# Graph attention with residual layernorm: the first group's masks turned as bytes, loads interleaved, three quads of two row tiles summed inside the prologue

## Chip, core and metric

One core of a Trainium2 chip (trn2) runs the whole program. The metric is device microseconds of one execution. The kernel before has a median of 835.49 us over three runs.

## The reference, cut to what matters

Eight graphs (b) of 2048 nodes with 256 features; `adj` is int32, 2048 x 2048 for each graph.

```python
Wh = jnp.einsum('bnd,od->bno', x, W)
s1, s2 = Wh @ a[:D, 0], Wh @ a[D:, 0]
e = leaky_relu(s1[:, :, None] + s2[:, None, :], 0.2)
e = jnp.where(adj > 0, e, -9e15)
h = jnp.einsum('bij,bjd->bid', softmax(e), Wh)
out = layernorm(x + h)
```

## The kernel before

**Work.** A row tile is 128 nodes, a group is four row tiles (512 rows), and there are 32 groups, so 128 steps `s`, one for each row tile. A quad is the adjacency of one group's 512 rows against 512 columns, 1 MB as int32; a group has four quads, one for every four column tiles. The exponentials of the scores are split into factors: for each node there are `dj`, folded into the values `v`, and two half-precision words, and the weight of a pair is `max(s1r, word) * edge` (`weights`, L885), with `s1r` holding one word of each of the group's 512 rows, spread over all partitions, and `edge` a byte 0 or 1. TensorE then adds `w * v` over 16 column tiles into `acc` (`aggregate`, L502 and L503, one pair of matmuls for a column tile).

**Edges.** `mask_quad` (ScalarE, L646) or `first_mask` (VectorE, L847) turns a quad into bytes 0 or 1 of `mask`. The rows lie on partitions, but the weights need the columns there. So two quads are first merged into codes by VectorE: `fold` (L854) and `pack` (L862) shift and join bytes so that one word holds four edges. TensorE transposes a pair's code into `ps_c` (`code_pair`, L512: two transposes), and VectorE takes the bits out again into `ps_e` (`unpack`, L873 and L876, two instructions for a quad) ahead of that quad's four `weights` instructions.

**Values.** For each column tile `n` TensorE transposes x (`x_tile`, L487), ScalarE copies it (`x_high`, L617), VectorE makes the low half (`x_low`, L778), TensorE multiplies with W (`project`, L494, six matmuls), ScalarE makes `dj`, `qc` and the high half of `v` (`values`, L625 to L630), and VectorE the low half (`value_low`, L787). `xT` and `ps_w` have two buffers each; `x_high(n)` waits for `project(n-1)`, `project(n)` for `value_low(n-2)`. GpSimd forms the words from `qc` four tiles at a time (`four_words`, L404).

**Prologue.** `first_batch` on each engine handles the 16 column tiles of graph 0 and, by lists of `n` written by hand, the first group's four quads: VectorE masks quads 0 and 1 (n = 2, 4), folds and packs, and makes the weights of a quad at n = 5, 8, 12, 15 (`first_quad`); ScalarE masks quads 2 to 6 at n = 5, 8, 12, 14, 15, copies the first `s1r` at n = 5 and stores the words of groups 1 and 2 to memory (`store_row`, L637) at n = 8, 12. SyncE loads such a row back into all partitions as the `s1r` of its group (L340) once it has landed. Quads 4 to 7 belong to group 1.

**Steps.** From step 0 on, each step `s` has on TensorE: at even `s` a `code_pair`, then `x_tile(s+17)`, `project(s+16)` and 16 pairs of `aggregate`; on VectorE: at odd steps `fold` and `pack`, then finishing the row tile of step s-1 (L815 to L828), `unpack` and `weights` of quad s+4, and `value_low(s+16)`; on ScalarE: `upper_half(s-1)`, `x_high(s+17)`, `values(s+16)`, `mask_quad(s+7)` and the normalising of older rows. The `code_pair` at s = 2 is for quads 6 and 7 and waits until quad 5 has been unpacked, which VectorE does in its step 1. Step 4 is the first of group 1.

**The SyncE queue** is in order: x tiles 0 to 3 of 512 KB each (the fourth into `xr[1]`), quads 0 to 3, x of group 4, quads (1,0) to (1,2) each after a mask count, x of group 5, the row for `s1r[1]` after its store (L340), quad (1,3), quad (2,0), the first residual x into `xr[0]` (L352), and so on.

Of the kernel before, what the change touches and what calls it, by code (L numbers as in the profile page):

```python
# [67 lines left out]
def gat_kernel(nc, x, adj, W, a, out):  # L68
# [22 lines left out]
    with ExitStack() as ctx:  # L91
# [21 lines left out]
        xT = sb("xT", [P, 2, 2, KB, P], F16)  # L113
        yb = sb("yb", [P, 2, R, D])
        dj = sb("dj", [P, 2])
        qc = sb("qc", [P, STEPS, 2])
# [47 lines left out]
        mask_ok = sem("mask_ok")  # L164
        folded = sem("folded")
        code_ok = sem("code_ok")
        codeT_ps = sem("codeT_ps")
        edges_ok = sem("edges_ok")
        w_ok = sem("w_ok")
# [76 lines left out]
        edge_words = ps_e[:].bitcast(I32).rearrange("p (k w) -> p k w", k=2)  # L246
        edge_bytes = ps_e[:].bitcast(U8)
        HI, LO = 0, 1

        block = ctx.enter_context(nc.Block())  # L250

# [42 lines left out]
        def _(sp):  # L294
# [21 lines left out]
            def load_x(X):  # L316
# [3 lines left out]
                    sp.wait_ge(xT_ps, (X - (3 if X > 6 else 4)) * 4 + 4)  # L320
                sp.dma_start(home, x_rows(X)).then_inc(signal, 16)

            for X in range(4):
                load_x(X)
            for c in range(4):
                load_quad(0, c, 0)
            load_x(4)
            for c in range(3):
                load_quad(1, c, c + 1)

            def group(b, gp, gpar, par):
                G = b * GN + gp * 2 + gpar
                if G + 6 < GROUPS:
                    load_x(G + 6)
                if -1 <= G < GROUPS - 2:

                    src = s1_dram[bass.ds(G + 2, 1), :].broadcast_to([P, GR])
                    wait(sp, s1_out[gpar], 32 * b + 16 * gp + 32)
                    wait(sp, w_ok, G * 4 + 4)
                    sp.dma_start(s1r[:, gpar], src).then_inc(s1_in[gpar], 16)  # L340

                for c in range(4):
                    X, slot = (G + 2, 3) if c == 0 else (G + 3, c - 1)
                    if X < GROUPS:

                        load_quad(X, slot, G * 4 + c + 8)
                    if c == 1 and G < GROUPS - 1:

                        wait(sp, mean_ok, G * 4)
                        if G < 1:  # L350
                            sp.wait_ge(xT_ps, G * 4 + 16)
                        sp.dma_start(xr[:, (gpar + 1) % 2], x_rows(G + 1)).then_inc(xr_in[(gpar + 1) % 2], 16)  # L352

            group(-1, 1, 1, 1)
            run(group)
# [108 lines left out]
        def _(pe):  # L464
# [25 lines left out]
            def project(i):  # L490

                for kb in range(KB):
                    for xp, wp in PARTS:
                        mm = pe.matmul(ps_w[i][:, 0:PM], xT[:, i, xp, kb, :], wt_hl[:, wp, kb, :],  # L494
                                       start=(kb == 0 and xp + wp == 0), stop=(kb == KB - 1 and wp == 1))
                mm.then_inc(wh_ps, 1)

# [8 lines left out]

            def code_pair(pair, half, unpacked):

                wait(pe, code_ok, pair + 1)
                wait(pe, edges_ok, unpacked)  # L510
                for i in range(2):
                    mm = pe.transpose(ps_c[:, (half * 2 + i) * P:(half * 2 + i + 1) * P],  # L512
                                      code[:, half, i * P:(i + 1) * P].bitcast(F32), ident[:])
                mm.then_inc(codeT_ps, 1)

            def first_batch():

                x_tile(0)
                x_tile(1)
                pe.wait_ge(wt_lo_ok, 1)  # L520
                for n in range(NT):
                    pe.wait_ge(xT_ok, n + 1)
                    if n + 2 <= NT:
                        x_tile(n + 2)
                    wait(pe, lo_ok, n - 1)
                    project(n % 2)
                    if n == 5:

                        pe.wait_ge(words_ok, 1)
                        for i in range(TQ):  # L530
                            mm = pe.transpose(acc[0][:, i * P:(i + 1) * P], words[:, i, 0:1].broadcast_to([P, P]), ident[:])
                        mm.then_inc(row_ps, 1)
                        code_pair(0, 0, 0)
                    if n == 10:
                        code_pair(1, 1, 2)

            first_batch()

            def group(b, gp, gpar, par):
                for c in range(4):  # L540
                    at = At(b, gp, gpar, c, par)
                    s, G, n, m = at.s, at.G, at.s + 16, at.s + 4
                    if at.split and c % 2 == 0 and s > 0:
                        code_pair(G * 2 + 2 + c // 2, c // 2, m)

                    if at.xpose or at.proj:
                        pe.wait_ge(xT_ok, n + 1)
                    if at.xpose:
                        x_tile(n + 1)
                    if at.proj:  # L550

                        pe.wait_ge(lo_ok, n - 1)
                        project(c % 2)
# [48 lines left out]
        def _(act):  # L602
# [10 lines left out]
            def x_high(n):  # L613

                act.wait_ge(xT_ps, n + 1)
                wait(act, wh_ps, n - 1)
                nc.scalar.activation(xT[:, n % 2, 0], ps_x[n % 2][:, 0:KB * P].rearrange("p (k o) -> p k o", k=KB),  # L617
                                     ACT.Copy, scale=XW_SCALE).then_inc(xT_hi_ok, 1)

            def values(n):  # L620
# [19 lines left out]
            def mask_quad(q):  # L640

                slot = q % TQ
                act.wait_ge(adj_in[slot], (q // TQ + 1) * 16)
                wait(act, code_ok, (q - TQ) // 2 + 1)
# [44 lines left out]
            def first_batch():  # L689

                for n in range(NT):
# [57 lines left out]
        def _(dve):  # L749
# [25 lines left out]
            def x_low(n):  # L775

                dve.wait_ge(xT_hi_ok, n + 1)
                nc.vector.scalar_tensor_tensor(out=xT[:, n % 2, 1],  # L778
                                               in0=ps_x[n % 2][:, 0:KB * P].rearrange("p (k o) -> p k o", k=KB),
                                               scalar=XW_SCALE, in1=xT[:, n % 2, 0],  # L780
                                               op0=ALU.mult, op1=ALU.subtract).then_inc(xT_ok, 1)

            def value_low(n):
# [73 lines left out]

            def pack(pair, half):

                wait(dve, folded, pair + 1)  # L860
                wait(dve, codeT_ps, pair - 1)
                nc.vector.scalar_tensor_tensor(out=code[:, half], in0=quarters[:, half, 2],  # L862
                                               scalar=bits[:, 2:3], in1=quarters[:, half, 0],
                                               op0=ALU.logical_shift_left, op1=ALU.bitwise_or).then_inc(code_ok, 1)

            def unpack(c, pair, m):

                wait(dve, codeT_ps, pair + 1)
                wait(dve, w_ok, m)
                for i in range(2):  # L870
                    k = c % 2 * 2 + i
# [7 lines left out]

            def weights(c, m, slot, first):  # L880

                wait(dve, edges_ok, m + 1)
                wait(dve, words_ok, first + c + 1)
                for j in range(TQ):
                    last = nc.vector.scalar_tensor_tensor(out=w[:, slot, c * TQ + j], in0=s1r[:, slot],  # L885
                                                          scalar=words[:, (first + c) * TQ + j, 1:2],
                                                          in1=edge_bytes[:, j * GR:(j + 1) * GR],
                                                          op0=ALU.max, op1=ALU.mult)
                last.then_inc(w_ok, 1)

            def first_quad(q):

                unpack(q, q // 2, q)
                dve.wait_ge(s1_in[0], 16)
                weights(q, q, 0, 0)

            def first_batch():

                for n in range(NT):
                    if n + 2 <= NT:  # L900
                        x_low(n + 2)
                    value_low(n)
                    if n == 2:
                        first_mask(0)
                    if n == 4:
                        first_mask(1)
                        fold(0, 0)
                        pack(0, 0)
                    if n == 9:
                        fold(1, 1)  # L910
                        pack(1, 1)
                    if n == 15:
                        fold(2, 0)
                        pack(2, 0)
                    if n in (5, 8, 12, 15):
                        first_quad((5, 8, 12, 15).index(n))

            first_batch()

# [154 lines left out]
```

## Time and profile before

| quantity | value |
|---|---|
| three runs | 835.3, 835.49, 837.74 us |
| profiled execution, its own time | 836.37 us |
| its span | 834.6 us |
| TensorE busy | 806.4 us, 97% of the span |
| VectorE busy | 758.5 us, 91% |
| ScalarE busy | 627.9 us, 75% |
| GpSimd busy | 195.6 us, 23% |
| granted TensorE clock, mean | 0.99 of full speed |
| memory read / written | 176.16 / 16.84 MB |
| share of TensorE in the chain that ended last | 93% |

The profiled execution's own time is 1.77 us above its span, which runs from the first to the last instruction. The busy share is an average over a short prologue and a long steady stretch; the chain that ended last tells which engine holds the end back and where.

### The profile page before, as it was taken

The numbers are of one execution on the slowest core, as the hardware profiler recorded it, in microseconds if no ns is written. First come the engines' busy times: TensorE is split into PE (matmuls) and PEld (weight loads), VectorE is DVE, ScalarE is ACT, GpSimd is POOL, SyncE is SP. The second block draws the span as 40 slices with busy tenths as digits, with TensorE's granted clock in tenths as the row PEclk, the third lists the DMA queues.
The fourth block names the chain that finished last, engine by engine and source line by source line (L and its number), as shares of the span: only waits on it lengthen the run. The fifth ranks groups of instructions, "written<-read, shape, count | busy, mean of one in ns | idle before, by whom it ended". The sixth has DMA issues, their size and how long they took to land.

```text
span 834.6 us, 16209 instructions
## 1 busy us (share of the span) xinstructions
PE 806.4 (97%) x5266; PEld 524.2 (63%) x5266; DVE 758.5 (91%) x1761; ACT 627.9 (75%) x1158; POOL 195.6 (23%) x741
## 2 busy tenths in 40 slices
PE   6579999999999999999999999999999999999996
PEld 4446666666666666666666666666666666666663
DVE  4789999999999999999999999999999999999972
ACT  4687878878788787787887887877878878777622
POOL 0002222222222222222222222222222222222222
PEclk9799999999999999999999999999999999999999
DMA  9699998888887888988888888878888777788301
GB/s 314 206 222 289 257 256 239 243 265 273 234 237 214 232 269 267 260 216 240 232 254 260 266 235 230 237 233 263 267 249 236 217 236 231 239 263 234 113 24 49
DMA packets 140005, 194.06 MB, mean 233 GB/s; under 512 B 21008, under 2 KB 70416, under 8 KB 139920
## 3 DMA queue, kind: packets, MB, share of 16 engines
q1 hardware_dynamic: 106640, 176.18, 72.3%
q10 hardware_dynamic: 33280, 16.84, 6.9%
q8 instruction: 42, 0.69, 0.4%
q14 instruction: 43, 0.35, 0.2%
HBM read 176.16 MB, written 16.84 MB: 231 GB/s over the span
## 4 chain that ended last, share of the span: by engine, by line
PE 93%; DVE 1%; ACT 0%; issue 0%; POOL 0%; POOLq 0%
PE acc L502 53%; PE acc L503 27%; PE ps_w L494 9%; PE ps_x L487 3%; PE ps_c L512 2%; DVE w L885 0%; ACT yb L680 0%; POOL rs L453 0%; DVE ps_e L876 0%; DVE st L970 0%; DVE z L815 0%; ACT upper L660 0%; POOLq L91 0%; DVE mv L972 0%; POOL ve L447 0%
## 5 line engine op out<-in xcount | busy, mean ns | idle before, releaser
L502 PE MATMUL acc<-v,w 128*128 128x512 f16 x2048 | 672.0, 379 | 0.5 <-DVE w L885 0.5
L503 PE MATMUL acc<-v,w 128*128 128x256 f16 x2048 | 558.1, 272 | 0.0
L885 DVE SCALAR_TENSOR_TENSOR w<-s1r,words,ps_e 128x512 f32<-128x512 f32 x512 | 348.3, 742 | 5.8 <-issue 0.4
L502 PEld LDWEIGHTS acc<-v,w 128*128 128x128 f16 x2048 | 200.2, 98 | 230.0 <-DVE w L885 0.7
L646 ACT ACTIVATE mask<-adj_q,consts 128x2048 uint8<-128x2048 int32 x126 | 326.3, 2590 | 5.0 <-issue 2.5
L503 PEld LDWEIGHTS acc<-v,w 128*128 128x128 f16 x2048 | 200.3, 98 | 23.7
L660 ACT ACTIVATE upper<-acc 128x256 f32<-128x256 f32 x128 | 49.0, 383 | 121.1 <-PE acc L503 121.1
L494 PE MATMUL ps_w<-wt_hl,xT 128*128 128x258 f16 x768 | 111.2, 282 | 4.6 <-DVE v L787 4.4
L434 POOL TENSOR_SCALAR ve<-ssq 128x1 f32<-128x1 f32 x127 | 24.2, 190 | 331.7 <-ACT sq L667 331.7
L876 DVE TENSOR_SCALAR ps_e<-ps_c,bits 128x256 int32<-128x256 int32 x192 | 98.7, 544 | 0.0
L815 DVE TENSOR_TENSOR z<-acc,upper 128x256 f32<-128x256 f32 x128 | 54.2, 423 | 43.4 <-ACT upper L660 40.2
L494 PEld LDWEIGHTS ps_w<-wt_hl,xT 128*128 128x128 f16 x768 | 76.8, 101 | 16.5 <-DVE xT L778 3.9
L667 ACT ACTIVATE sq<-yb,nmu 128x256 f32<-128x256 f32 x127 | 64.2, 506 | 27.5 <-ACT yb L680 16.7
L680 ACT ACTIVATE yb<-yb,nb,rs 128x256 f32<-128x256 f32 x128 | 75.1, 587 | 2.8 <-POOL nb L456 2.8
L438 POOL TENSOR_TENSOR rs<-ve,consts 128x1 f32<-128x1 f32 x127 | 69.6, 548 | 18.7
L787 DVE SCALAR_TENSOR_TENSOR v<-ps_w,dj,v 128x256 f16<-128x256 f32 x128 | 61.1, 478 | 3.6 <-ACT v L630 3.6
L828 DVE SCALAR_TENSOR_TENSOR yb<-z,rd,xr 128x255 f32<-128x255 f32 x128 | 61.5, 481 | 2.6
L427 POOL TENSOR_TENSOR tot<-sums,xr 128x1 f32<-128x1 f32 x127 | 24.1, 190 | 157.0 <-DVE yb L828 156.4
L630 ACT ACTIVATE v<-ps_w,dj 128x256 f16<-128x256 f32 x128 | 60.8, 475 | 0.0
L778 DVE SCALAR_TENSOR_TENSOR xT<-ps_x,xT 128x256 f16<-128x256 f32 x128 | 53.6, 418 | 7.9 <-ACT xT L617 7.2
L617 ACT ACTIVATE xT<-ps_x 128x256 f16<-128x256 f32 x128 | 48.7, 381 | 14.2 <-PE ps_w L494 10.9
L625 ACT ACTIVATE dj<-ps_w,consts 128x1 f32<-128x1 f32 x128 | 33.4, 261 | 27.6 <-PE ps_w L494 27.6
(72 smaller groups left out, 429.2 us busy)
## 6 DMA issues: line engine op xcount, KB each, us to landing
adj_q<-in_adj SPq DMA_DIRECT2D x128, 1024.0 KB, 11.6
xr<-in_x SPq DMA_DIRECT2D x33, 512.0 KB, 14.2
xg<-in_x SPq DMA_DIRECT2D x31, 512.0 KB, 9.2
out_y<-yb ACTq DMA_DIRECT2D x31, 512.0 KB, 13.7
s1r<-s_rows SPq DMA_DIRECT2D x31, 256.0 KB, 9.0
s_rows<-words ACTq DMA_DIRECT2D x31, 2.0 KB, 10.4
out_y<-yb ACTq DMA_DIRECT2D x1, 384.0 KB, 2.8
w_sb<-in_L_gnn_W SPq DMA_DIRECT2D x1, 256.0 KB, 2.8
```

The costliest lines, as they stand in the source:

```text
L438: nc.gpsimd.tensor_tensor(rs[:, i:i + 1], ve[:, slot, row:row + 1], consts[:, 1:2], ALU.pow).then_inc(pool_chain, 1)
L494: mm = pe.matmul(ps_w[i][:, 0:PM], xT[:, i, xp, kb, :], wt_hl[:, wp, kb, :], start=(kb == 0 and xp + wp == 0), stop=(kb == KB - 1 and wp = ...
L502: pe.matmul(acc[c % 2][:], w_half[:, gpar, t, HIGH, rows], vt, start=(t == 0), stop=False)
L503: mm = pe.matmul(acc[c % 2][:, 0:D], w_half[:, gpar, t, LOW, rows], vt[:, 0:D], start=False, stop=(t == NT - 1))
L630: nc.scalar.activation(v[:, n // NT % 2, n % NT, HI], bank[:, NX:NX + D], ACT.Identity, scale=dj[:, i:i + 1]).then_inc(hi_ok, 1)
L646: nc.scalar.activation(bytes_of[:, slot * QC * R:(slot + 1) * QC * R].rearrange("p (j r) -> p r j", r=R), adj_q[:, slot], ACT.Sign, bias=c ...
L667: nc.scalar.activation(sq[:], yb[:, slot, row], ACT.Square, bias=nmu[:, slot, row:row + 1], accum_out=ssq[:, slot, row:row + 1]).then_inc( ...
L680: nc.scalar.activation(yb[:, slot, row], yb[:, slot, row], ACT.Identity, bias=nb[:, i:i + 1], scale=rs[:, i:i + 1]).then_inc(o_ok, 1)
L787: nc.vector.scalar_tensor_tensor(out=vt[:, LO], in0=ps_w[i][:, NX:NX + D], scalar=dj[:, i:i + 1], in1=vt[:, HI], op0=ALU.mult, op1=ALU.sub ...
L828: nc.vector.scalar_tensor_tensor(out=yb[:, self.slot, self.c, 0:D1], in0=z[:, 0:D1], scalar=rd[:, i:i + 1], in1=xr[:, self.slot, self.c, 0 ...
L876: last = nc.vector.tensor_scalar(edge_words[:, i], codeT[:, c // 2], bits[:, k:k + 1], bits[:, 0:1], ALU.logical_shift_right, ALU.bitwise_and)
L885: last = nc.vector.scalar_tensor_tensor(out=w[:, slot, c * TQ + j], in0=s1r[:, slot], scalar=words[:, (first + c) * TQ + j, 1:2], in1=edge ...
```

## The change

It edits only the prologue and what touches it.

- `first_batch` no longer folds, packs, transposes codes and unpacks quads 0 to 3. TensorE transposes the mask bytes themselves, four 128 x 128 tiles for a quad (`first_edges`, at n = 3, 4, 9, 13), into `ps_c` and `ps_e` in turn, and `weights` reads the bytes there. The pair counts of codes and edges start at quad 4.
- VectorE masks quad 0 ahead of the loop and quad 1 at n = 1. The fold and pack of quads 4 and 5 move behind the weights of quad 3.
- `first_sums(q)` adds quad q's four column tiles for row tiles 0 and 1 into both `acc` banks: quad 0 at n = 9, quad 1 at n = 13, quad 2 in step 0. Steps 0 and 1 then add quad 3 alone. `code_pair(2, ...)` stands behind step 0's sums.
- `xT` has three buffers; `x_high(n)` waits for `project(n-2)`.
- ScalarE stores its rows at n = 10 and 13 and masks quads 5 and 6 after the loop, which is also after `values(15)`; `x_high(17)`, in step 0, stays behind them.
- SyncE loads x and quads in turns (x0, quad 0, x1, quad 1, ...), then the first residual, x of group 4, quads (1,0) to (1,3).

```diff
+    XT = 3
+    QD = 4
             for X in range(4):
                 load_x(X)
+                load_quad(0, X, 0)
+            load_residual(0)
+            load_x(4)
             for c in range(4):
-                load_quad(0, c, 0)
-            load_x(4)
-            for c in range(3):
                 load_quad(1, c, c + 1)
...
+            def first_sums(q):
+                pe.wait_ge(w_ok, q + 1)
+                pe.wait_ge(lo_ok, q * TQ + TQ)
+                for c in range(2):
+                    aggregate(c, 0, 0, range(q * TQ, q * TQ + TQ))
+            def first_edges(q):
+                pe.wait_ge(mask_ok, q + 1)
+                wait(pe, w_ok, q - 1)
+                for j in range(TQ):
+                    mm = pe.transpose(first_bank[q % 2][:, j * P:(j + 1) * P],
+                                      mask[:, (q % TQ * TQ + j) * P:(q % TQ * TQ + j + 1) * P], ident[:])
+                mm.then_inc(first_ps, 1)
...
-                    project(n % 2)
+                    project(n)
+                    if n in (9, 13):
+                        first_sums((9, 13).index(n))
+                    if n in (3, 4, 9, 13):
+                        first_edges((3, 4, 9, 13).index(n))
-                        code_pair(0, 0, 0)
-                    if n == 10:
-                        code_pair(1, 1, 2)
...
                     for q in range(4):
-                        if s == 0 and q == 3:
-                            code_pair(2, 0, 4)
+                        if s < 2 and q < 2:
+                            continue
+                        if s == 1 and q == 2:
+                            continue
+                        if s == 0 and q == 2:
+                            first_sums(2)
+                            continue
...
                     mm.then_inc(acc_ps, 1)
+                    if s == 0:
+                        code_pair(2, 0, 4)
...
-                wait(act, wh_ps, n - 1)
+                wait(act, wh_ps, n - XT + 1)
...
-                    if n in (8, 12):
-                        store_row(n // 4 - 1)
-                    if n in (5, 8, 12, 14, 15):
-                        mask_quad((5, 8, 12, 14, 15).index(n) + 2)
+                    if n in (10, 13):
+                        store_row((10, 13).index(n) + 1)
+                    if n in (5, 8, 12):
+                        mask_quad((5, 8, 12).index(n) + 2)
+                mask_quad(5)
+                mask_quad(6)
...
+                first_mask(0)
                 for n in range(NT):
...
-                    if n == 2:
-                        first_mask(0)
-                    if n == 4:
+                    if quad is not None:
+                        first_weights(quad)
+                    if n == 1:
                         first_mask(1)
-                        fold(0, 0)
-                        pack(0, 0)
-                    if n == 9:
-                        fold(1, 1)
-                        pack(1, 1)
-                    if n == 15:
-                        fold(2, 0)
-                        pack(2, 0)
+                fold(2, 0)
+                pack(2, 0)
```

## Rows read from the trace of the kernel before

**Rows 1.** The windows view: prologue and steady stretch, columns as it prints them
```profile
0.00:54.50 54.50, 33.28 (x184) 23.95 (x184) 35.74 (x88) 35.46 (x85) 2.91 (x14) 0.87 0.83 241
...
62.10:834.60 772.50, 765.58 (x5034) 495.63 (x5034) 715.24 (x1657) 587.56 (x1067) 192.15 (x724) 1.00 0.79 231
```

**Rows 2.** The chain that ended last: start us, us, what
```profile
51.74 2.73 DVE w L885 x4
54.52 0.39 PE acc L502
...
62.10 0.41 PE ps_c L512 x2
```

**Rows 3.** The timeline, ScalarE (start us, us, engine, line, operation, idle before)
```profile
16.48 0.38 ACT L617 ACTIVATE xT<-ps_x 128x256 f16<-128x256 f32 x1 [0.23 <-PE ps_w L494]
...
17.75 0.38 ACT L617 ACTIVATE xT<-ps_x 128x256 f16<-128x256 f32 x1 [0.23 <-PE ps_w L494]
...
28.75 2.72 ACTq L637 DMA_DIRECT2D s_rows<-words  x1
31.58 2.56 ACT L646 ACTIVATE mask<-adj_q,consts 128x2048 uint8<-128x2048 int32 x1 [2.35 <-issue]
34.01 0.35 ACT L617 ACTIVATE xT<-ps_x 128x256 f16<-128x256 f32 x1
...
34.92 0.39 ACT L617 ACTIVATE xT<-ps_x 128x256 f16<-128x256 f32 x1
```

**Rows 4.** The timeline, VectorE
```profile
16.68 1.37 DVE L847 TENSOR_SCALAR mask<-adj_q 128x2048 uint8<-128x2048 int32 x1
...
26.38 0.41 DVE L778 SCALAR_TENSOR_TENSOR xT<-ps_x,xT 128x256 f16<-128x256 f32 x1
...
27.11 0.41 DVE L778 SCALAR_TENSOR_TENSOR xT<-ps_x,xT 128x256 f16<-128x256 f32 x1
...
49.47 0.74 DVE L854 SCALAR_TENSOR_TENSOR mask<-mask,bits 128x512 int32<-128x512 int32 x1
...
50.65 1.00 DVE L876 TENSOR_SCALAR ps_e<-ps_c,bits 128x256 int32<-128x256 int32 x2
...
55.74 2.72 DVE L885 SCALAR_TENSOR_TENSOR w<-s1r,words,ps_e 128x512 f32<-128x512 f32 x4
```

**Rows 5.** The timeline, TensorE
```profile
22.11 0.44 PE L512 MATMUL ps_c<-ident,code 128*128 128x128 f32 x2 [2.04 <-DVE code L862]
...
36.78 0.69 PE L512 MATMUL ps_c<-ident,code 128*128 128x128 f32 x2 [6.14 <-DVE code L862]
...
46.57 1.45 PE L494 MATMUL ps_w<-wt_hl,xT 128*128 128x258 f16 x6 [3.64 <-DVE v L787]
...
68.43 0.38 PE L487 MATMUL ps_x<-ident,xg 128*128 128x128 f32 x2
...
69.31 0.38 PE L502 MATMUL acc<-v,w 128*128 128x512 f16 x1
...
69.63 0.38 PE L502 MATMUL acc<-v,w 128*128 128x512 f16 x1
```

**Rows 6.** The windows view, single microseconds near two restarts of TensorE
```profile
26.00:27.00 1.00, 0.15 (x1) 0.15 (x2) 1.00 (x3) 0.95 (x4) 0.26 (x2) 0.99 1.09 395
49.00:50.00 1.00, 1.00 (x6) 0.54 (x5) 0.93 (x2) 1.00 (x2) 0.20 (x1) 0.54 0.95 108
```

**Rows 7.** Landings of the store (L637) and of loads, us from issue
```profile
DMA to landing us min/median/max: 9.3/10.4/14.5
...
s1r<-s_rows SPq DMA_DIRECT2D x1, 256.0 KB, 5.8
...
adj_q<-in_adj SPq DMA_DIRECT2D x1, 1024.0 KB, 11.9
...
s1r<-s_rows SPq DMA_DIRECT2D x3, 256.0 KB, 16.6
...
s1r<-s_rows SPq DMA_DIRECT2D x31, 256.0 KB, 9.0
```

More of the change, by code:

```diff
@@ L166, in gat_kernel @@
         code_ok = sem("code_ok")
+        first_ps = sem("first_ps")
         codeT_ps = sem("codeT_ps")
@@ L248, in gat_kernel @@
         HI, LO = 0, 1
+        first_bank = [ps_c, ps_e]
         block = ctx.enter_context(nc.Block())
@@ L343, in group @@
                     X, slot = (G + 2, 3) if c == 0 else (G + 3, c - 1)
-                    if X < GROUPS:
+                    if 1 < X < GROUPS:
                         load_quad(X, slot, G * 4 + c + 8)
-                    if c == 1 and G < GROUPS - 1:
+                    if c == 1 and 0 <= G < GROUPS - 1:
                         wait(sp, mean_ok, G * 4)
-                        if G < 1:
-                            sp.wait_ge(xT_ps, G * 4 + 16)
-                        sp.dma_start(xr[:, (gpar + 1) % 2], x_rows(G + 1)).then_inc(xr_in[(gpar + 1) % 2], 16)
+                        if G == 0:
+                            sp.wait_ge(xT_ps, NT)
+                        load_residual(G + 1)
             group(-1, 1, 1, 1)
@@ L488, in x_tile, with project @@
                 mm.then_inc(xT_ps, 1)
-            def project(i):
+            def project(n):
+                i = n % 2
                 for kb in range(KB):
                     for xp, wp in PARTS:
-                        mm = pe.matmul(ps_w[i][:, 0:PM], xT[:, i, xp, kb, :], wt_hl[:, wp, kb, :],
+                        mm = pe.matmul(ps_w[i][:, 0:PM], xT[:, n % XT, xp, kb, :], wt_hl[:, wp, kb, :],
                                        start=(kb == 0 and xp + wp == 0), stop=(kb == KB - 1 and wp == 1))
@@ L507, in code_pair @@
             def code_pair(pair, half, unpacked):
-                wait(pe, code_ok, pair + 1)
-                wait(pe, edges_ok, unpacked)
+                if pair == QD // 2:
+                    pe.wait_ge(w_ok, QD - 1)
+                wait(pe, code_ok, pair - QD // 2 + 1)
+                wait(pe, edges_ok, unpacked - QD)
                 for i in range(2):
@@ L643, in mask_quad @@
                 act.wait_ge(adj_in[slot], (q // TQ + 1) * 16)
-                wait(act, code_ok, (q - TQ) // 2 + 1)
+                if q < QD + TQ:
+                    wait(act, first_ps, q - TQ + 1)
+                else:
+                    act.wait_ge(code_ok, (q - TQ - QD) // 2 + 1)
                 act.wait_ge(mask_ok, q)
@@ L858, in pack @@
             def pack(pair, half):
-                wait(dve, folded, pair + 1)
-                wait(dve, codeT_ps, pair - 1)
+                wait(dve, folded, pair + 1 - QD // 2)
+                wait(dve, codeT_ps, pair - 1 - QD // 2)
                 nc.vector.scalar_tensor_tensor(out=code[:, half], in0=quarters[:, half, 2],
@@ L866, in unpack @@
             def unpack(c, pair, m):
-                wait(dve, codeT_ps, pair + 1)
+                wait(dve, codeT_ps, pair + 1 - QD // 2)
                 wait(dve, w_ok, m)
@@ L880, in weights @@
             def weights(c, m, slot, first):
-                wait(dve, edges_ok, m + 1)
+                if m < QD:
+                    wait(dve, first_ps, m + 1)
+                else:
+                    wait(dve, edges_ok, m - QD + 1)
+                edges = first_bank[m % 2][:].bitcast(U8) if m < QD else edge_bytes
                 wait(dve, words_ok, first + c + 1)
@@ L886, in weights, with first_weights @@
                                                           scalar=words[:, (first + c) * TQ + j, 1:2],
-                                                          in1=edge_bytes[:, j * GR:(j + 1) * GR],
+                                                          in1=edges[:, j * GR:(j + 1) * GR],
                                                           op0=ALU.max, op1=ALU.mult)
                 last.then_inc(w_ok, 1)
-            def first_quad(q):
-                unpack(q, q // 2, q)
+            def first_weights(q):
                 dve.wait_ge(s1_in[0], 16)
@@ L897, in first_batch @@
             def first_batch():
+                first_mask(0)
                 for n in range(NT):
+                    quad = (5, 8, 12, 15).index(n) if n in (5, 8, 12, 15) else None
                     if n + 2 <= NT:
```

14 lines of the change are left out of this document (7 added, 7 removed).

## The prediction, made before the changed kernel ran

> **What bounds the kernel now.** I read the windows first: from 62.10 us to the end TensorE is busy 765.58 of 772.50 us at a granted clock of 1.00, while in the first 54.5 us it works 33.28 us and the mean clock is 0.87 [rows 1]. Nothing in the steady stretch is edited, except for a third `xT` buffer, which can't speed up a full TensorE. So the change can only move the moment from which TensorE runs without a gap. The chain says where that is: VectorE's weights of quad 3 (51.74 to 54.47, called T below) release the sums at 54.52, and from the `code_pair` of step 2 at 62.10 on the chain is TensorE alone [rows 2]. That `code_pair` waits for VectorE's unpack of quad 5. It is my yardstick: whatever is early or late there moves the end by as much, provided that TensorE then runs on at full speed.
>
> **Prices.** ScalarE takes 0.91 us for a column tile back to back (34.01 to 34.92) and 1.27 us where it also waits for TensorE (16.48 to 17.75); a mask costs it 2.43 us (31.58 to 34.01); the first store held it 2.72 us [rows 3]. VectorE: first mask 1.37, a tile 0.73 (26.38 to 27.11), fold and pack 1.18 (49.47 to 50.65), unpack 1.0, weights of a quad 2.64 without the last drain [rows 4]. TensorE at full clock: transposes and projection of a tile 0.88 (68.43 to 69.31), a pair of sums 0.325 (69.31 to 69.63) [rows 5].
>
> **What the change removes and adds.** VectorE loses four unpacks (4.0 us) and two folds with packs (2.4 us). TensorE loses two code pairs (4 transposes) and gets 16 transposes at about 0.11 us each, net +1.3 us beside the other engines. Its sums are the same number; 24 pairs (7.8 us) are made ahead of quad 3's weights, where before 12 pairs were (hidden too) and 12 stood in step 1. So step 1 gets 3.9 us shorter on TensorE. Does that pay? No, not by itself: before, step 2's `code_pair` already began only as VectorE finished quad 5's unpack, so TensorE will simply wait longer there. The yardstick is VectorE's time for quad 5, and that hangs on the start of quad 4's weights (55.74 before; 6.36 us later TensorE goes on) [rows 2, 4].
>
> **The prologue's new length.** ScalarE carries it. Tile 5's values ended at 20.7 before; I take 19.7, since the mask of quad 0 (1.37 us) moves into a hole ahead of the loop, and the byte transposes give back about 0.4. Then: copy of `s1r` 0.5; three masks 7.3 instead of five ahead of the last weights; the first store 2.72 again, for it is again the first of its queue, and 0.4 as an estimate for the second (bounds for both together: next to nothing and 5.4), 3.1; ten tiles, between 0.91 and 1.27 each, I take 1.1 = 11.0; and 1.2 us where the sums of quad 0 with quad 2's edges (2.6 + 0.4) outlast the mask of tile 8 that covers most of them. The sums at tile 13 lie beside the mask of tile 12 and the weights of quad 2. 19.7 + 0.5 + 7.3 + 3.1 + 11.0 + 1.2 = 42.8 us. VectorE adds 0.4 and 2.7: T is about 45.9, against 54.47. The stall of 6.14 us, in which TensorE waited for the code of quads 2 and 3, is gone, as is the one of 3.64 us behind two masks [rows 3, 5].
>
> **What is late next.** Three things are wanted for quad 4's weights.
> - Masks of quads 5 and 6 now come after tile 15, and `x_high(17)` is queued behind both: 42.8 + 4.9 + 0.3 = 48.0; `x_low(17)` 48.4 (VectorE waits 1 us for it, its fold and pack being done by 47.1); unpack to 49.4.
> - The row for `s1r[1]`: the store moves from tile 8 to tile 10, by the sum above at 19.7 + 0.5 + 4.9 + 5.5 + 1.2 = 31.8. The store of before took 10.3 us (page median 10.4) and the load 5.8: 47.9 [rows 7]. I take the 5.8, as the queue is as empty then as it was before. SyncE's quads (2,0) on are behind this row, as they were before.
> - The residual, late before, is loaded early now; it costs nothing.
>
> So quad 4's weights start at 49.4. I add 0.6: half of what it costs if the gap on TensorE behind the long store issue (2 us, as the 2.04 us gap before 22.11 was) puts tiles 12 and 13 at the lower clock. 50.0 + 6.36 = 56.4: the yardstick comes 5.7 us early.
>
> **The clock.** Step 1 on TensorE waits for `x_low(17)` (49.0 with the 0.6), then has 0.9 + 1.3 us of work, so from 51.2 to 56.4 there is nothing to do. After idle times of 2.04, 6.14 and 3.64 us it started again at half clock, 1.2 instead of 2.4 GHz: from 22.11 until just before 26.85 (0.99 granted in that microsecond), and from 46.57 to the end of the 49 to 50 window (0.54), that is 3.3 us with 1.45 us for six matmuls [rows 5, 6]. Before, TensorE hardly paused ahead of 62.10, so this is new: 3.3 us at half speed lose 1.65 us, in a place where TensorE is the bound. Bounds: nothing, and 3.9 us at half clock (22.11 to 26.0), about 2.0. I take 1.65. The Trainium skill (TensorE: Matmul & The Clock Gate, section Part 1: The HAM clock gate) has the monitor run free of the kernel's start, so that the same pause may or may not cost; by a pause that costs nothing the sum would be 5.7 us, by the rows 4.05 us.
>
> **Sum.** 5.7 - 1.65 = 4.05 us. The profiled execution took 836.37 us (span 834.6), so 832.3; the median of the runs lies 0.88 below that execution, so the forecast is 831.4 us.
>
> **The rivals.**
> 1. *The clock stays up, or the prologue is shorter.* For it: one pause of three may fall well, and 1.1 us for a tile could be 0.91 (1.9 us less), the store's 2.72 could be 0.38. Then the `s1r` row is the bound at 47.9: 54.3, 7.8 early at best; with 1.65 lost 6.2, with 5.7 and no loss 5.7. I take 6.3: 829.2 us. Chance 0.25.
> 2. *The row for `s1r[1]` at its usual pace.* Page medians, 10.4 and 9.0, put it at 51.2, and at 51.8 if tiles 6 to 10 take 0.6 more [rows 7]: up to 1.8 us later than the forecast, gain 2.3, 833.2 us. A late quad (2,0) or (2,1), whose masks are needed for step 3's fold, costs about the same (the first quad behind the row took 11.9 us before, so it lands at about 54.5, is masked at 57.1, and step 2 on VectorE, at 58.8, needs ScalarE free of it: 1.7 us to spare). Chance 0.20.
> 3. *The other side: the row lands late enough to make it slower.* VectorE stands at quad 4's weights, and every later thing is behind it. The point: the gain is gone when these start after 55.74 - 1.65 = 54.1, thus if store and load together take over 22.3 us. The slowest store is 14.5 and the three early loads have a median of 16.6: 31.1 us, start at 62.9, which is 8.8 beyond the point: 844.3 us [rows 7]. For it: the store moved back by two tiles and the only fast load was one into an empty queue. Against it: at 42 us the queue has nothing to move here, for quad (1,3) and x of group 5 are issued 10 us earlier. The `Fixed` cost of a transfer in the skill (DMA: Bandwidth & Descriptors, section Anatomy of one DMA) is 2.0 us; by that the row would never be a bound and the chance nil, but the rows show 10.3. Chance 0.05.
> 4. *The sums run at half clock.* If TensorE is at 1.2 GHz through tiles 9 to 15, three `first_sums` cost 5.2 instead of 2.6 each, and two of them and half of the third are then uncovered: 6.5 later than 831.4, 837.9 us. Against it: with two quads' bytes turned at tiles 3 and 4 its gaps are shorter than before. Chance 0.04.
>
> **How the numbers follow.** Forecast 0.46, rivals 0.25, 0.20, 0.05 and 0.04. A change of 0.3% (2.5 us) is what a measurement here can tell, so faster means under 833.0. The forecast is on that side but for 0.02, rival 1 wholly, rival 2 by 0.08: 0.77. Same: 0.02 + 0.12 + 0.01 = 0.15. Slower: rivals 3 and 4 but for 0.01: 0.08. The range reaches from 827.8 (7.7 early and no loss, the row as bound) to 834.3 (rival 2 with both delays, some 1 us more).
>
> **What would show it.** In the changed profile: no L873 or L876 ahead of quad 4's, weights of quad 3 ending at 44 to 48, a second wait of VectorE ahead of quad 4's unpack for ScalarE's `xT`; a pause of TensorE of 4 to 6 us ahead of step 2's `code_pair`, at 55 to 58; a granted clock of 0.5 behind it for about 3 us, and 1.00 later. The steady stretch from there should have 772.5 us plus the clock's loss. The forecast is wrong if weights of quad 4 wait for the `s1r` load, if TensorE pauses again in steps 2 to 6 (then VectorE or the masks became the bound), or if the sums at tiles 9 and 13 take over 3 us each.

## The result and the profile after

The changed kernel has a median of 831.18 us (829.82 to 832.77, five runs) against 835.49 us; the ratio is 0.9947, 95% interval 0.9927 to 0.9966, so 4.3 us or 0.5% faster. The forecast was 831.4 us. Its profiled execution took 832.77 us, with a span of 831.0 us (before 836.37 and 834.6). In spans the gain is 3.6 us, and all of the following is in spans unless it says median. Three executions of the variants below took 958, 2861 and 4857 us, far above all others of their kernels, and are left out of every median and ratio.

First the windows view of the changed kernel, cut at the `code_pair` of step 2 (the yardstick of the prediction) and where the clock rises again. Columns: stretch, its length, busy time of TensorE, of its weight loads, of VectorE, ScalarE and GpSimd (instructions in brackets), granted clock, DMA share, GB/s.

```profile
56.14:60.90 4.76, 4.76 (x19) 2.96 (x20) 4.72 (x12) 3.17 (x8) 1.21 (x5) 0.50 1.05 112
60.90:831.00 770.10, 763.20 (x5017) 493.50 (x5015) 711.19 (x1646) 584.59 (x1060) 190.36 (x720) 1.00 0.78 231
```

The yardstick is at 56.14 instead of 62.10, 5.96 us early. From there on the kernel takes 4.76 + 770.10 = 774.86 us, against 772.50 before [rows 1]: 2.36 us are given back. 4.76 us at half speed are 2.38. The two terms account for the 3.6.

The chain that ended last, from tile 10 to step 2 (start, us, what; the hand-over rows of VectorE's step 1 between are left out):

```profile
31.44 12.04 DMA s_rows<-words
...
43.49 6.26 DMA s1r<-s_rows
...
49.77 2.72 DVE w L929 x4
52.50 0.40 DVE v L827
52.89 0.66 DVE mask L894
...
55.08 0.93 DVE ps_e L916 x2
...
56.14 0.66 PE ps_c L523 x2
56.80 0.43 PE ps_x L495 x2
57.23 1.29 PE ps_w L503 x6
```

The first two rows are what the reader is to see. Before, the chain that the profile shows began at 51.19 us, was VectorE's until the weights of quad 3 ended and TensorE's from 54.52 on [rows 2], with no transfer in it; now it goes through memory, for 18.3 us: the store of 512 words of group 1 and the load that spreads them.

The timeline of VectorE in the changed kernel (start, duration, line, operation; in brackets the idle time before it and what ended it):

```profile
9.93 1.37 DVE L887 TENSOR_SCALAR mask<-adj_q 128x2048 uint8<-128x2048 int32 x1
...
20.27 2.72 DVE L929 SCALAR_TENSOR_TENSOR w<-s1r,words,ps_c 128x512 f32<-128x512 f32 x4
...
40.26 2.71 DVE L929 SCALAR_TENSOR_TENSOR w<-s1r,words,ps_e 128x512 f32<-128x512 f32 x4
42.89 0.74 DVE L894 SCALAR_TENSOR_TENSOR mask<-mask,bits 128x512 int32<-128x512 int32 x1
43.67 0.48 DVE L902 SCALAR_TENSOR_TENSOR code<-mask,bits 128x256 int32<-128x256 int32 x1
45.27 0.42 DVE L818 SCALAR_TENSOR_TENSOR xT<-ps_x,xT 128x256 f16<-128x256 f32 x1 [1.12 <-ACT xT L652]
45.61 0.48 DVE L913 TENSOR_SCALAR ps_e<-ps_c,bits 128x256 int32<-128x256 int32 x1
46.00 0.54 DVE L916 TENSOR_SCALAR ps_e<-ps_c,bits 128x256 int32<-128x256 int32 x1
49.77 2.72 DVE L929 SCALAR_TENSOR_TENSOR w<-s1r,words,ps_e 128x512 f32<-128x512 f32 x4 [3.23 <-DMA s1r<-s_rows]
```

Quad 3's weights end at 42.9 (before 54.5), which is 11.6 us earlier, and only half of that reaches the yardstick. Quad 4's unpack ends at 46.5, behind the wait for `xT` that was expected, and its weights then wait for the row.

From the timelines of ScalarE and TensorE, the two rows in which the prediction's prices failed:

```profile
31.44 0.42 ACTq L672 DMA_DIRECT2D s_rows<-words  x1
```

```profile
56.14 0.66 PE L523 MATMUL ps_c<-ident,code 128*128 128x128 f32 x2 [7.99 <-DVE ps_e L916]
```

The first store holds ScalarE's queue 0.42 us, not 2.72 [rows 3], and TensorE pauses 8.0 us, not 5.2.

### The profile page after: what moved, and what is told of

The parts are those of the page before. It is cut to its first block, busy times and chain, and to the rows that moved or that the text cites. A ratio compares the mean times of both kernels' runs of the same rounds, so it can differ in the third digit from the quotient of the medians.

```text
span 831.0 us, 16216 instructions
## 1 busy us (share of the span) xinstructions
PE 805.3 (97%) x5278; PEld 523.8 (63%) x5278; DVE 753.0 (91%) x1749; ACT 628.1 (76%) x1158; POOL 194.4 (23%) x741
## 4 chain that ended last, share of the span: by engine, by line
PE 94%; DMA 3%; DVE 1%; ACT 1%; issue 0%; POOL 0%; SPq 0%; POOLq 0%; ACTq 0%; DVEq 0%
PE acc L511 53%; PE acc L512 27%; PE ps_w L503 10%; PE ps_x L495 3%; PE ps_c L523 2%; DMA s_rows<-words 1%; DMA s1r<-s_rows 1%; DVE w L929 0%; DMA a_sb<-in_L_gnn_a 0%; ACT mask L684 0%; PE acc L482 0%; DVE v L827 0%; DVE mask L887 0%; PE acc L477 0%; ACT dj L660 0%
## 5 line engine op out<-in xcount | busy, mean ns | idle before, releaser
L929 DVE SCALAR_TENSOR_TENSOR w<-s1r,words,ps_e 128x512 f32<-128x512 f32 x504 | 342.8, 742 | 8.2 <-DMA s1r<-s_rows 3.2
L503 PE MATMUL ps_w<-wt_hl,xT 128*128 128x258 f16 x768 | 108.5, 278 | 1.2 <-DVE v L827 1.1
L916 DVE TENSOR_SCALAR ps_e<-ps_c,bits 128x256 int32<-128x256 int32 x186 | 95.7, 545 | 0.0
L495 PE MATMUL ps_x<-ident,xg 128*128 128x128 f32 x248 | 49.2, 282 | 5.7 <-DVE xT L818 3.6
## 6 DMA issues: line engine op xcount, KB each, us to landing
out_y<-yb ACTq DMA_DIRECT2D x31, 512.0 KB, 13.3
```

Source lines behind the costliest of these rows:

```text
L503: mm = pe.matmul(ps_w[i][:, 0:PM], xT[:, n % XT, xp, kb, :], wt_hl[:, wp, kb, :], start=(kb == 0 and xp + wp == 0), stop=(kb == KB - 1 and ...
L916: last = nc.vector.tensor_scalar(edge_words[:, i], codeT[:, c // 2], bits[:, k:k + 1], bits[:, 0:1], ALU.logical_shift_right, ALU.bitwise_and)
```

## Experiments

Every profile has its own span; "yardstick" is the start of step 2's `code_pair`, and "rest" is the span less the yardstick. A ratio compares the runs of a kernel with those of the kernel before on the same chip. It is close to a ratio of means, so it differs a little from a quotient of medians. e0 to e3 ran in one group, e9, e4, e5 and b1 on another chip in a second, the last four rows on the first chip in a third; the kernel before had medians of 835.55, 835.28 and 836.40 in them, so across groups the ratios are what can be compared.

| kernel | quad 4's weights start | yardstick | rest | median | ratio, 95% interval |
|---|---|---|---|---|---|
| before | 55.74 | 62.10 | 772.5 | 835.49 | 1 |
| changed (first profile) | 49.77 | 56.14 | 774.9 | 831.18 | 0.9947 (0.9927 to 0.9966) |
| e0_changed | 48.11 | 54.48 | 774.8 | 831.09 | 0.9943 (0.9929 to 0.9958) |
| e1_store8 | 48.90 | 55.27 | 773.8 | 831.95 | 0.9950 (0.9935 to 0.9966) |
| e2_no_sums | 48.26 | 54.62 | 774.2 | 830.74 | 0.9937 (0.9923 to 0.9951) |
| e3_busy_pause | 49.68 | 56.04 | 772.5 | 829.78 | 0.9924 (0.9910 to 0.9938) |
| e9_row_tensor | 47.22 | 53.58 | 774.5 | 829.61 | 0.9928 (0.9915 to 0.9941) |
| e4_two_xT | 49.10 | 55.46 | 774.4 | 831.70 | 0.9957 (0.9943 to 0.9971) |
| e5_loads_before | 48.62 | 54.99 | 774.4 | 833.09 | 0.9969 (0.9958 to 0.9980) |
| b1_moves_only | 55.04 | 64.92 | 774.1 | 840.42 | 1.0056 (1.0039 to 1.0072) |
| b2_moves_residual | 54.61 | 60.97 | 774.9 | 837.60 | 1.0005 (0.9984 to 1.0025) |
| e13_residual_late | 47.87 | 58.29 | 774.4 | 835.23 | 0.9972 (0.9953 to 0.9991) |
| e11_row_xhigh_busy | 47.08 | 53.44 | 774.1 | 828.61 | 0.9891 (0.9863 to 0.9918) |
| e12_row_xhigh_nosums | 45.94 | 52.31 | 774.3 | 828.34 | 0.9891 (0.9865 to 0.9918) |

**The changed kernel again**, on one chip with the next three.

> The changed kernel again, beside the others on one chip: about 831 us, ratio to the kernel before 0.993 to 0.997. Both theories expect quad 4's weights at 49 to 51 us (waiting for the s1r load) and the code_pair of step 2 at 55.5 to 57 us.

Median 831.09. Here the row landed at 48.1 and the yardstick is at 54.48, a microsecond below the range expected, as are quad 4's weights. The two profiles of one kernel differ by 1.7 us in the row's landing and by 1.7 us in the span, 829.3 against 831.0: between these two, the landing of the row is the whole difference. Whether it also makes the spread of the other runs is not shown.

**The row stored two tiles earlier.**

```diff
-                    if n in (10, 13):
-                        store_row((10, 13).index(n) + 1)
+                    if n in (8, 13):
+                        store_row((8, 13).index(n) + 1)
```

> The first row is stored at tile 8 instead of tile 10, some 5 us earlier. Theory A (the way of the row, store and then load, is what quad 4's weights wait for): they start as soon as the unpack is done, at 46.5 to 47.5, so 2.5 to 3.3 us earlier; code_pair of step 2 at 52.9 to 54, and the time falls by 2 to 3.5 us to 828 to 829 (the clock's loss may change by 1 us either way). Theory B (the store only lands some 7 us after the loads have drained at 36.5 us, whenever it is issued): the row lands no earlier than 48.5, and the time falls by under 1.2 us.

Median 831.95, no gain: the outcome of theory B, but not for its reason. The chain that ended last shows why:

```profile
25.94 13.11 DMA s_rows<-words
...
39.06 9.81 DMA s1r<-s_rows
...
48.90 2.72 DVE w L929 x4
```

The store is issued 5.5 us earlier than in the first profile and lands 4.4 us earlier, but the load of the row then takes 9.8 us instead of 6.3. The store's issue now held ScalarE 2.74 us, as in the kernel before, and with it the mask of quad 3 and the load of quad (1,3) behind that mask (issued at 31.40 instead of 28.94). That load and the x tile behind it stand ahead of the row in the queue; that they slow it is the likely reason for the 9.8 us, not a tested one. The longer hold has a second effect: VectorE's unpack of quad 4 ends at 48.0 instead of 46.5, so even a row that landed at once would have brought only the 0.9 us that VectorE still waits for it. An issue price of 0.4 or 2.7 us goes with the moment: 2.7 at 25.9 here and at 28.75 before, 0.4 from 29.9 on in all others. What sets it stays open.

**The sums taken out of the prologue.**

```diff
-                    if n in (9, 13):
-                        first_sums((9, 13).index(n))
...
-                        if s < 2 and q < 2:
-                            continue
-                        if s == 1 and q == 2:
-                            continue
-                        if s == 0 and q == 2:
-                            first_sums(2)
-                            continue
```

> first_sums is left out and steps 0 and 1 add all four quads again. Theory A (TensorE's 3.9 us less in step 1 only lengthen its pause, and the sums at tile 9 delay the store): code_pair of step 2 no later than with the sums, at 54.5 to 56.2; the pause before it 2 to 4 us instead of 8; time 829 to 831.5, so the same or up to 2 us faster. Theory B (the early sums are the gain): 3 to 4 us slower than the changed kernel, 834 to 835.5.

Median 830.74, no slower than with them. Theory A holds: the pause ahead of the yardstick shrinks from 5.94 (e0_changed) to 4.14 us and the yardstick stays at 54.6. Quad 3's weights begin at 38.69 instead of 40.64, so the sums even cost the prologue 2 us, which the wait for the row hides in turn. So without them step 1 has 3.9 us more to do, begins 2 us earlier, and takes the other 2 us out of the pause. The clock still falls behind this shorter pause (0.50 granted from 56 to 58 us): the rest is only 0.6 us shorter.

**TensorE kept busy in its pause.** At the end of step 1:

```diff
+                    if s == 1:
+                        for _ in range(66):
+                            pe.matmul(ps_x[1][:, 0:D], w_half[:, 0, 0, HIGH, 0:P], v[:, 0, 0, HI], start=True, stop=True)
```

> 66 extra matmuls of 256 columns (7.2 us at full clock) write an unused bank in TensorE's pause after step 1; their results go nowhere. Theory A (the pause costs by the clock): granted clock stays 1.00 in steps 2 and 3, code_pair of step 2 at the same time within 0.5 us, and the time falls by 2 to 2.4 us to about 829. Theory B (the steady stretch has room to take the loss back, through VectorE's slack): the clock stays up and the time stays at 831 within 0.7.

Median 829.78, 1.3 us below e0_changed; in the profile the rest is back at the value of before. The windows of this kernel and of e0_changed from their yardsticks on:

```profile
56.04:828.50 772.46, 765.58 (x5034) 495.62 (x5034) 715.37 (x1657) 587.59 (x1068) 193.48 (x724) 1.00 0.79 232
```

```profile
54.48:829.30 774.82, 767.96 (x5034) 496.69 (x5034) 716.29 (x1657) 590.81 (x1068) 193.31 (x724) 1.00 0.77 232
...
55.00:56.00 1.00, 1.00 (x7) 0.74 (x5) 1.00 (x3) 1.00 (x1) 0.00 (x0) 0.50 1.06 378
```

The busy time of TensorE for the same 5034 matmuls is 765.58 us, to the digit that of before [rows 1], where e0_changed has 767.96 at a clock that starts at 0.50. So the pause costs 2.4 us through the clock. The runs also spread less (829.71 to 830.37). In the profile the row landed 1.6 us later than in e0_changed, and the yardstick with it, so the span fell by 0.8 us only; in the medians the fall is 1.3 us, below the 2 to 2.4 expected. Theory A holds in kind, with its price shown in one profile.

**The row turned on the core.** At tile 8 TensorE transposes the words of group 1 into `acc[1]` and ScalarE copies them to `s1r[1]`; its store and load are gone.

```diff
+                    if n == 8:
+                        pe.wait_ge(words_ok, 2)
+                        for i in range(TQ):
+                            mm = pe.transpose(acc[1][:, i * P:(i + 1) * P], words[:, TQ + i, 0:1].broadcast_to([P, P]), ident[:])
+                        mm.then_inc(row_ps, 1)
...
+                        act.wait_ge(row_ps, 2)
+                        nc.scalar.activation(s1r[:, 1], acc[1][:], ACT.Copy).then_inc(s1_in[1], 16)
```

> s1r[1] is no longer stored and loaded: TensorE turns its words at tile 8 and ScalarE copies them, as for group 0, so store and load of this row are gone. Theory A (the row's way through memory, some 11 to 13 us for the store and 5 to 6 for the load, holds quad 4's weights; issuing it earlier only moved it into the busy queue): quad 4's weights start right after the unpack, at 46.5 to 48, the code_pair of step 2 at 53 to 54.5, and the time is 828 to 829.5, 2 to 3 us below the changed kernel. Theory B (something else in the queue or on ScalarE, such as quad (2,0)'s landing, is as late as the row): under 1 us.

Median 829.61; by the ratios that is 1.3 us less than e0_changed, and the two intervals overlap. VectorE's wait for the row is gone (1.2 us in e0_changed and 3.2 in the first profile), and from 43 to 60 us its only wait left is the one for `xT`:

```profile
DVE xT L830 <- ACT xT L659: 1.1, 1, 1.1
```

Quad 4's weights start right behind the unpack, at 47.22, and the yardstick is at 53.58: both as theory A expected, while the time fell by less than its 2 to 3 us. The gain is this small because the next bound, the two masks ahead of `x_high(17)`, ends only 1 to 3 us ahead of the row.

**Two `xT` buffers again** (`XT = 2`).

> xT has two buffers again. With the row as the bound this can matter only through the tile at which the row is stored: a tile costs up to 0.3 us more of ScalarE, so the store comes 1 to 2 us later and so may all behind it; 831 to 833 us, code_pair of step 2 at 55 to 58. If the third buffer carried the gain, it would be over 833.

Median 831.70. The store is issued at 33.41 instead of 31.82 and lands 1 us later; the intervals overlap with those of e0_changed, so the third buffer is worth some 1 us at best by these profiles and does not carry the gain.

**The x tiles loaded ahead of the quads again.**

```diff
             for X in range(4):
                 load_x(X)
+            for X in range(4):
                 load_quad(0, X, 0)
```

> The x tiles 0 to 3 are loaded ahead of quads 0 to 3, as before. Quad 0 then lands at 13 to 14 us instead of ahead of 9.9, and VectorE, whose first mask stands ahead of its loop, waits for it: everything up to the row's store is 2.5 to 4 us later, and as the row is the bound, the code_pair of step 2 too, at 58 to 60; 833.5 to 835 us. If the loads' order does not matter, 831.

VectorE waits 3.6 us for quad 0 ahead of its first mask, as expected, but most of that is caught up by tile 10 (store at 32.39 instead of 31.82). Median 833.09, ratio 0.9969, so some 2 us of the gain hang on the turns. The profiled execution took 831.27 us, the second lowest of ten, and shows a yardstick of 54.99, below what was expected; where the median's 2 us arise is not in it.

**The moves alone, on the kernel before.** Masks 5 and 6, fold and pack of quads 4 and 5 behind tile 15, stores at tiles 10 and 13; codes, loads and sums as before.

```diff
-                    if n in (8, 12):
-                        store_row(n // 4 - 1)
-                    if n in (5, 8, 12, 14, 15):
-                        mask_quad((5, 8, 12, 14, 15).index(n) + 2)
+                    if n in (10, 13):
+                        store_row((10, 13).index(n) + 1)
+                    if n in (5, 8, 12):
+                        mask_quad((5, 8, 12).index(n) + 2)
+                mask_quad(5)
+                mask_quad(6)
```

> The kernel before with nothing but the moves: masks of quads 5 and 6 and the fold and pack of quads 4 and 5 behind tile 15, the stores at tiles 10 and 13; codes, loads, two xT buffers and the sums stay as before. Theory A (the gain came from shortening the prologue up to the row, by whatever edit): the weights of quad 3 end at 48 to 51, quad 4's start at 52 to 54, code_pair of step 2 at 58.5 to 60.5, and the time is 832 to 834, which leaves some 2 us of the gain to bytes and loads. If bytes without codes are all of the gain, 835 to 836.

Median 840.42, slower than before by 0.56%, outside both theories. Quad 3's weights end at 51.7 us, not at 48 to 51, and the yardstick is 2.8 us later than before. VectorE's timeline has the reason:

```profile
49.01 2.72 DVE L887 SCALAR_TENSOR_TENSOR w<-s1r,words,ps_e 128x512 f32<-128x512 f32 x4
...
63.33 0.52 DVE L830 SCALAR_TENSOR_TENSOR yb<-z,rd,xr 128x255 f32<-128x255 f32 x1 [3.39 <-DMA xr<-in_x]
```

The first residual x took 20.06 us to land and came after the weights were done; the finishing of row tile 0 stands ahead of quad 5's unpack. TensorE pauses 3.6 us ahead of the yardstick, and the rest is 1.6 us longer than before. That load was the part that I had priced at nothing, so two kernels ask about it.

**The moves with the residual loaded early**, behind quads 0 to 3:

```diff
+            sp.dma_start(xr[:, 0], x_rows(0)).then_inc(xr_in[0], 16)
             load_x(4)
...
-                    if c == 1 and G < GROUPS - 1:
+                    if c == 1 and 0 <= G < GROUPS - 1:
```

> The moves alone, as before, and the first residual loaded early in addition. Theory A: the wait of 3.4 us in step 1 is gone; weights of quad 4 at 54 to 56, code_pair of step 2 at 60.3 to 62, time 834.5 to 837, thus about the kernel before: the rest of the changed kernel's gain (5 us) is from bytes without codes and from the loads in turns, through the tile at which row and last weights come. Theory B (moves and residual carry the gain): 831 to 833.

Yardstick 60.97, median 837.60, ratio 1.0005. The 3.4 us wait is gone, but moves and residual together give nothing against the kernel before: the yardstick is 1.1 us earlier, and the rest is 2.4 us longer, for a mask then waits 6.5 us for its quad and TensorE stands still for 2.1 us behind the yardstick. Theory A: what is left of the gain, quad 4's weights at 48 or 49 instead of 54.6, lies with the bytes without codes and the loads in turns (by e5_loads_before some 2 us from the latter). The share of the bytes is what remains after the others; no run has them alone.

**The changed kernel with the residual loaded late:**

```diff
-            load_residual(0)
...
-                    if c == 1 and 0 <= G < GROUPS - 1:
+                    if c == 1 and G < GROUPS - 1:
```

> The changed kernel with the first residual x (512 KB for xr[0]) issued where it was before, behind the s1r row and quad (2,0). Theory A (its early load, which the prediction priced at nothing, is a condition of the gain): it lands at 60 to 64 us, VectorE waits for it in step 1, code_pair of step 2 at 61.5 to 66, and the time is 837 to 841. Theory B (the residual has room): 831 to 832.

```profile
56.70 0.52 DVE L867 SCALAR_TENSOR_TENSOR yb<-z,rd,xr 128x255 f32<-128x255 f32 x1 [3.94 <-DMA xr<-in_x]
```

It lands 13.3 us after its issue, at 56.6 us, sooner than expected, yet VectorE waits 3.94 us for it and the yardstick is at 58.29. Median 835.23, below the 837 to 841 expected. The ratio of 0.9972 against 0.9943 says that half of the gain is lost; by the profiles it is more, 3.4 of 5.3 us of span (832.7 against e0_changed's 829.3 and 834.6 before). Theory A in kind, below it in size.

**What the runs point to.** Two kernels have the row turned on the core, and `x_high(17)` ahead of the mask of quad 6:

```diff
                 mask_quad(5)
+                x_high(NT + 1)
                 mask_quad(6)
```

The first adds 30 extra matmuls in the pause, the second has no `first_sums`.

> The row for s1r[1] turned on the core, x_high(17) ahead of the mask of quad 6, and 30 extra matmuls of 256 columns (3.3 us) in the pause. The next bound after the row is the mask pair ahead of x_high(17): quad 4's weights at 45 to 46.5, code_pair of step 2 at 51.5 to 53, clock 1.00 throughout, so span 824 to 825.5 and time 825.5 to 827.5. If quad (2,0) or (2,1) is then late, a new pause of 1 to 3 us stands in steps 2 to 5 and the time is 828 to 829.5.

> The same without the extra matmuls and without first_sums: step 1 has its 12 pairs back. Theory A (the sums still buy nothing, for the pause of TensorE ahead of step 2 is longer than 3.9 us, and their absence shortens the pause, so the clock stays up more often): code_pair of step 2 at 51.5 to 53, time 826 to 828. If the early sums matter once the row is gone: 829 or more.

Medians 828.61 and 828.34, both at a ratio of 0.9891 (0.9863 and 0.9865 to 0.9918). They beat both kernels, by 1.1% and, from the ratios, by 0.5% against the changed one (0.3% by the medians). The first missed its main case, in quad 4's weights (47.08), yardstick (53.44) and time, and falls into its other case, 828 to 829.5. The second has its yardstick at 52.31 as expected, but its rest stays at 774.3 and its time is above 826 to 828. The next bound is that other case, the load of a quad of group 2. ScalarE, VectorE and TensorE of e12_row_xhigh_nosums:

```profile
66.35 2.59 ACT L682 ACTIVATE mask<-adj_q,consts 128x2048 uint8<-128x2048 int32 x1 [5.86 <-DMA adj_q<-in_adj]
```

```profile
70.17 0.42 DVE L859 TENSOR_TENSOR z<-acc,upper 128x256 f32<-128x256 f32 x1 [3.33 <-ACT upper L696]
```

```profile
78.83 0.41 PE L523 MATMUL ps_c<-ident,code 128*128 128x128 f32 x2 [1.55 <-DVE ps_e L920]
```

A mask waits 5.9 us for its quad, VectorE waits 3.3 us for the `upper` that ScalarE makes behind this mask, and TensorE pauses 1.55 us at a later `code_pair`. Against e9_row_tensor the yardstick is 1.3 us earlier and TensorE's busy time behind it 1.6 us shorter, 2.9 us together, but the span is only 1.5 us shorter: half of it is lost to loads behind the prologue.

## The prediction, point by point

- **The yardstick.** Right as an idea: in all of the profiles the span is the yardstick plus 772.5 us plus what the clock or a late load costs. Predicted 56.4; measured 56.14 and 54.48.
- **How it came out at that value.** This step failed, by two errors of opposite sign. "The prologue's new length" was 3 us too long: ScalarE was done with tile 15 at 39.7 instead of 42.8, of which 2.3 us is the store's issue (0.42 for 2.72) and the rest the tiles and the wait at the sums. "The row for `s1r[1]`" was priced too short: issued at 31.44 (31.8 predicted), it took 12.0 + 6.3 us, not 10.3 + 5.8, and came at 49.75, not 47.9. The forecast held the unpack (49.4, measured 46.5) to be the later of the two; it was the row. Nor was there a gap of TensorE behind a long store issue, for which 0.6 us had been added. That the forecast's 50.0 met the measured 49.77 is therefore luck. What happened is rival 2's mechanism, with 51.2 to 51.8 as its price, on top of rival 1's short issue and shorter prologue; e9_row_tensor shows the row as the bound.
- **Its own signs of being wrong.** One of them came: "if weights of quad 4 wait for the `s1r` load" (3.2 us in the first profile, 1.2 in e0_changed). Quad 3's weights ended at 42.9, outside "44 to 48", and TensorE's pause was 8.0 us, not 4 to 6 (5.9 in e0_changed). The other signs agree: no L913 or L916 ahead of quad 4's, the wait for `xT`, half clock behind the pause.
- **"Step 1 gets shorter, which does not pay by itself".** Shown by e2_no_sums. The reason given was half right, though. The prediction had step 2's `code_pair` wait for VectorE in the kernel before; in the trace the two engines were level there, VectorE done with quad 5's unpack at 61.96 us and TensorE with its sums at 62.07, without a pause. The chain ran through TensorE's sums from 54.52 on. VectorE's last instruction and TensorE's last piece of the chain ahead of 62.10:

```profile
60.96 1.00 DVE L876 TENSOR_SCALAR ps_e<-ps_c,bits 128x256 int32<-128x256 int32 x2
```

```profile
61.96 0.11 PE acc L503
```

  So shorter sums alone could have brought 0.1 us before, and they bring nothing now, because without them TensorE still waits for VectorE at the yardstick (4.1 us in e2_no_sums, 1.4 in e12_row_xhigh_nosums).
- **"The residual costs nothing".** It costs nothing, but it is a condition: without the early load half of the gain or more is lost (e13_residual_late). In the kernel before it had landed at 59.6 us for an instruction at 60.55; I had looked at its load for a cost and not for a gain.
- **The clock.** The mechanism held, and its price was too low: 1.65 us from a restart of 3.3 us at half clock, measured 4.76 us at half clock and 2.4 us (e3_busy_pause takes it away). With the pause at 5.9 us in e0_changed the loss was the same. The Trainium skill (TensorE: Matmul & The Clock Gate, section Part 1: The HAM clock gate) has the monitor run free of the kernel's start; the profiles agree in so far as nearly equal pauses cost differently: the rest is 773.8 us behind a pause of 5.6 (e1_store8) and 774.8 behind one of 5.9 (e0_changed). All eight profiles with a pause of 4.1 to 10.1 us lost something (rest 773.8 to 774.9).
- **The sum.** 4.05 us predicted; the first profile has 5.96 - 2.36 = 3.6, e0_changed 7.62 - 2.32 = 5.3, the medians differ by 4.3. The sum is right in size, but one of its terms is two errors that cancel and the other was 0.7 us too small.
- **Rivals 3 and 4.** Not seen: store and load together took 15.2 to 22.9 us in these kernels, the longest from the early issue of e1_store8, and the `first_sums` ran at full clock (2.6 us from 27.03). The 2.0 us that rival 3 cites from the Trainium skill (DMA: Bandwidth & Descriptors, section Anatomy of one DMA) stands there for DMAs that GpSimd issues. The row's store goes through ScalarE's queue and measured 12.0 us.

## To carry to other kernels

When a full engine bounds the steady stretch, find the one event from which it runs without a gap, and cost each edit of a prologue by whether it moves that event: here 11.6 us on VectorE became 6, since a row sent through memory was late next, and 3.9 us of TensorE work made ahead bought nothing, for TensorE had a pause in that place. A pause ahead of a full TensorE costs twice, for here it restarted at half clock: filling all but 0.9 us of it with idle matmuls gave 2.4 us back in the profile, while leaving 3.9 us of real work there, with 4.1 us of pause behind it, gave back 0.6. Before pricing a moved load at nothing, ask how late it was: one that was hidden by 1 us becomes the bound as soon as the rest gets faster.

## What was not expected of the hardware

- The store of 512 single words for group 1 takes 8.2 to 13.6 us, also while the DMA engines move next to nothing. In the changed kernel it was in flight from 31.44 to 43.49, and in each microsecond from 38 to 43 the windows show 8 GB/s or less (columns as above, the last two of them):

```profile
41.00:42.00 1.00, 1.00 (x8) 0.61 (x7) 1.00 (x2) 1.00 (x1) 0.00 (x0) 1.00 0.00 0
42.00:43.00 1.00, 1.00 (x8) 0.51 (x6) 1.00 (x3) 0.89 (x2) 0.00 (x0) 1.00 0.05 8
```

  In the seven profiles of the changed kernel and its variants that store this row at tile 10 it was issued between 29.9 and 33.4 us and landed between 42.4 and 44.8, with no relation between the two: 29.87 to 43.02, 31.16 to 44.75, 33.41 to 43.82. What holds the landing there was not found; in the two variants of the kernel before, issued at 32.5 and 33.1, it landed at 40.7 and 42.1. The Trainium skill (DMA: Bandwidth & Descriptors, section Anatomy of one DMA) gives a fixed cost of about 2.0 us for a DMA that GpSimd issues. This one is issued by ScalarE and took four to seven times as long; here the measurement decides.
- The 256 KB row that is read from one place into all partitions took 3.8 to 7.0 us with an empty queue and 9.8 with two loads ahead.
- The issue of the same store holds ScalarE 0.4 or 2.7 us, by the moment.
